# Attention inside a two-layer kernel: another order of TensorE's work in a step, and a later transpose of the maxima

## What was changed

In a step, TensorE's order was: first half of the maxima, score 0, second half of the maxima, score 1, values, scores 2 and 3. It becomes: first half, scores 0 and 1, values, second half, scores 2 and 3. VectorE's transpose of a block's maxima stood behind the first step of the next block; it now stands in that block's second step, between the two reductions. The last block's transpose stays behind the last step. Here u is the step in the block, and b the block.

```diff
                 for half in range(2):
+                    if (u, half) == (1, 1) and b > 0:
+                        turn(b - 1)
                     dve.wait_ge(mx_ready, 2 * g + half + 1)
                     v.tensor_reduce(mx[:, b % 2, 2 * u + half:2 * u + half + 1],
...
             for g in range(STEPS):
                 maxima(g)
                 b = g // TC
-                if g % TC == 0 and b > 0:
-                    turn(b - 1)
                 if g % TC == 3 and b % H == 8 and b > H:
                     invert(b // H - 1)
...
                 if i + LEAD < STEPS:
                     maxima_half(i + LEAD, 0)
                 scores(i, 0)
-                if i + LEAD < STEPS:
-                    maxima_half(i + LEAD, 1)
                 scores(i, 1)
                 if i >= 2:
                     weigh_values(i - 2)
+                if i + LEAD < STEPS:
+                    maxima_half(i + LEAD, 1)
                 scores(i, 2)
                 scores(i, 3)
```

## What the kernel has to compute

```python
qkv = x @ wqkv.T + bqkv
q, k, v = jnp.split(qkv, 3, axis=-1)
q = q.reshape(B, S, H, dh).transpose(0, 2, 1, 3)
k = k.reshape(B, S, H, dh).transpose(0, 2, 1, 3)
v = v.reshape(B, S, H, dh).transpose(0, 2, 1, 3)
scores = jnp.einsum('bhqd,bhkd->bhqk', q, k) / jnp.sqrt(jnp.float32(dh))
attn = jax.nn.softmax(scores, axis=-1)
ctx = jnp.einsum('bhqk,bhkd->bhqd', attn, v)
```

## The kernel as it stood

| what | value |
|---|---|
| time, median of 3 runs | 1180.73 us (1179.65 to 1182.09) |
| span of the profiled execution | 1179.7 us |
| TensorE busy | 1101.7 us, 93% |
| VectorE busy | 909.8 us, 77% |
| ScalarE busy | 814.9 us, 69% |
| GpSimd busy | 347.7 us, 29% |
| VectorE, reductions to maxima, 512 | 593.9 us, mean 1212 ns |
| ScalarE, exponentials, 1,024 | 559.1 us, mean about 604 ns |
| TensorE, idle before scores, for ScalarE, 100 to 680 us | 266.4 us |
| TensorE, idle before maxima, for VectorE, 100 to 680 us | 97.0 us |

### Its profile

One profiled execution on the slowest core, in us unless ns is written; L12 is line 12 of the kernel. 1 busy time (PEld: TensorE's weight loads), 2 busy tenths in 40 slices (PEclk: granted clock), 3 DMA queues, 4 the chain that ended last, 5 costly groups with the idle time before them and its releaser, 6 DMA issues.

```text
span 1179.7 us, 19442 instructions
## 1 busy us (share of the span) xinstructions
PE 1101.7 (93%) x6337; PEld 446.2 (38%) x6337; DVE 909.8 (77%) x1413; ACT 814.9 (69%) x1512; POOL 347.7 (29%) x852
## 2 busy tenths in 40 slices
PE   5979999999999999999999999999999988899990
PEld 2412222222222222222222235444444453799990
DVE  3589999999999999999999964433334878856665
ACT  2668888888888888888888874433333665345554
POOL 0366654225322253222322212000000000647662
PEclk9779999999999999999999999999999989999995
DMA  3313322032200222100201025110000000557764
GB/s 114 137 31 79 79 78 64 29 88 56 57 29 30 71 64 56 40 29 30 69 30 40 29 73 222 50 36 18 18 18 18 10 28 8 176 191 234 239 190 123
DMA packets 65495, 87.87 MB, mean 74 GB/s; under 512 B 28578, under 2 KB 39818, under 8 KB 64882
## 3 DMA queue, kind: packets, MB, share of 16 engines
q1 hardware_dynamic: 52434, 70.94, 18.9%
q0 software_dynamic: 10208, 13.45, 4.9%
q10 hardware_dynamic: 2758, 2.28, 0.6%
HBM read 60.83 MB, written 25.76 MB: 73 GB/s over the span
## 4 chain that ended last, share of the span: by engine, by line
PE 39%; issue 34%; POOL 19%; DVE 4%; DMA 2%; ACT 2%; POOLq 0%; SPq 0%; ACTq 0%; DVEq 0%
PE PS L1767 9%; PE PS L1757 9%; PE PS L1960 7%; POOL neg_m L643 6%; POOL big L456 4%; PE PS L1970 3%; POOL big L474 2%; PE PS L1532 1%; DVE mx L1079 1%; POOL m_cols L648 1%; POOL m_rest L649 1%; POOL m_cols L650 1%; POOL m_rest L651 1%; POOL m_cols L652 1%; PE PS L1916 1%
## 5 line engine op out<-in xcount | busy, mean ns | idle before, releaser
L1079 DVE TENSOR_REDUCE mx<-PS 128x1 f32<-128x1024 f32 x512 | 593.9, 1212 | 20.7 <-PE PS L1604 10.2
L1619 PE MATMUL PS<-big 59*128 59x512 bf16 x1024 | 294.9, 387 | 7.5 <-ACT xnT L814 1.8
L1604 PE MATMUL PS<-big 56*128 56x512 bf16 x1024 | 201.6, 385 | 16.3 <-DVE mx L1079 8.5
L814 ACT ACTIVATE xn<-PS 128x512 f32<-128x512 f32 x340 | 185.7, 604 | 27.0 <-PE PS L1619 27.0
L814 ACT ACTIVATE ctx_sb<-PS 128x512 f32<-128x512 f32 x344 | 187.8, 604 | 23.0 <-PE PS L1619 23.0
L814 ACT ACTIVATE xnT<-PS 128x512 f32<-128x512 f32 x340 | 185.6, 605 | 21.6 <-PE PS L1619 21.6
L1619 PEld LDWEIGHTS PS<-big 59*128 59x128 bf16 x1024 | 72.7, 93 | 322.1 <-ACT ctx_sb L814 97.1
L643 POOL TENSOR_SCALAR neg_m<-mx 128x1 f32<-128x1 f32 x256 | 68.9, 287 | 370.7 <-DVE mx L1079 370.7
L1209 DVE TENSOR_TENSOR ctx_sb<-big,PS 128x512 f32<-128x512 f32 x128 | 87.8, 687 | 116.3 <-PE PS L1767 70.4
L866 ACT ACTIVATE big<-PS,col_sb 128x512 f32<-128x512 f32 x128 | 87.8, 687 | 123.1 <-PE PS L1757 113.1
L702 POOL DMA_INDIRECT late<-xn_dram,gate_p x47 | 54.9, 1167 | 311.3 <-DVE gate_p L1410 274.3
(11 more groups left out here) (250 smaller groups left out, 1011.9 us busy)
## 6 DMA issues: line engine op xcount, KB each, us to landing
big<-in_w_in SPq DMA_DIRECT2D x47, 512.0 KB, 3.7
o_dram<-o_sum SPq DMA_DIRECT2D x64, 256.0 KB, 2.3
big<-parts_dram POOLq DMA_DIRECT2D x42, 128.0 KB, 4.6
w_bufs<-in_w SPq DMA_DIRECT2D x16, 256.0 KB, 2.6
big<-in_w_out SPq DMA_DIRECT2D x2, 2048.0 KB, 12.2
w_bufs<-o_dram SPq DMA_DIRECT2D x3, 1024.0 KB, 5.3
big<-parts_dram SPq DMA_DIRECT2D x62, 48.0 KB
big<-m_dram SPq DMA_DIRECT2D x128, 3.0 KB
```

The source lines that it names most:

```text
L814: nc.scalar.activation(probs[i % SLOTS][:, r, :], PS[:, SB + n % SLOTS, :], ACT.Exp, scale=DH ** -0.5).then_inc(exp_done, 1)
L1079: v.tensor_reduce(mx[:, b % 2, 2 * u + half:2 * u + half + 1], PS[:, MB + 2 * half:MB + 2 * half + 2, :].rearrange("p b n -> p (b n)"), AX ...
L1604: mm = pe.matmul(PS[:, MB + 2 * half + k, :], q_all[rows_of, h, t * P:(t + 1) * P], k_all[rows_of, h, half * CH:(half + 1) * CH], start=Tr ...
L1619: pe.matmul(PS[:, SB + n % SLOTS, :], k_all[rows_of, h, at:at + P], q_all[rows_of, h, qc * CH:(qc + 1) * CH], start=True, stop=True).then_ ...
```

## Expected

The prediction took a loop through ScalarE, not VectorE, to bound the attention steps. Its one counted term, 248 steps x 0.16 us = 40 us slower, stood behind a forecast of 1219 us, range 1196 to 1238 us.

## On the chip

Change in run time: +4.7%.

The changed kernel takes 1237.67 us (median of four runs, 1237.39 to 1239.67) for 1181.41 us of the kernel before in the same comparison: a ratio of 1.0473, 95% interval 1.0451 to 1.0494, about 56 us slower. The profiled execution has a span of 1235.8 us for 1179.7 us. No instruction was added or taken away (19,442 in both), so no work was added: the same work waits longer.

What follows compares the result with a forecast made beforehand.

Steps and rivals of the forecast that it cites:

- The loop: Plain attention steps: a loop through ScalarE sets 2.39 us; the second maximum, hidden before, joins it, making 2.61 us.
- 0.16 us a step: 248 attention steps: slowdown counted from the mean step of 2.45 us, 40 us in all.
- not counting 0.22: Attention steps: in one of four, ScalarE's output copy already delays score 2's exponential, overlapping the maximum pair's 0.22 us.
- VectorE is not the limit: Plain attention steps: VectorE, 96% busy, does not set the period; two reductions fit in 2.26 us, under 2.39 us.
- The rival: Attention steps: VectorE limits; saving its 0.29 us wait gives about 2.35 us, 25 us less, 1156 us; faster: 0.13.
- The rows of maxima: Blocks after the later transpose: rows still land before their block needs them, by about 1 us.

## Afterwards

### Why the prediction was right on the loop and missed the rows

**The loop: right.** The prediction said that the step's length is set by a loop (score 2, its exponential, score 1 of the next step in the freed bank, values, score 2), that the second maximum stood hidden in TensorE's wait for ScalarE, and that the change puts it on the loop. It said 2.61 us a step; a plain step takes 2.61 us for 2.39 us, and a block of four steps 10.43 us for 9.76 us. This is the main cause of the slowdown: with the new order alone, the transpose left where it was, the kernel took 1223.76 us for 1182.19 us, a ratio of 1.0359 and 42 us. The prediction's 0.16 us a step, 40 us, was right (a block of four grew by 0.67 us), and so was its reason for not counting 0.22: one step in four, the one with ScalarE's copy of an output, already took 2.59 us before, and takes 2.61 us like the others after. With the pair one score later, behind score 2 and off the loop, plain blocks went back to 9.76 us and the kernel to 1192.18 us. The figures do not quite add up, though: 1180.7 + 40 is 1220.7 us and not the forecast 1219 us.

**VectorE is not the limit: right.** The rival was that VectorE, busy 96% before, sets the time, so that relieving it would gain 25 us. With each reduction halved, from 1.2 to 0.7 us, the changed kernel's plain block kept its 10.43 us. The late transpose with the old order left plain blocks at 9.76 us, so VectorE's waits for GpSimd had not been paid for either; and with the second maximum served one score later still, the block was 9.76 us too. The margin in the kernel before was small: its reductions started 1.13 us apart where they followed each other without a wait (405.46 and 406.59 us, timeline), so two take 2.26 us of the step's 2.39 us. Halving them with the old order was not run. (The rival's own sum was loose: it names 0.29 us saved, but its 2.35 us a step is only 0.10 us under the mean.)

**The rows of maxima: wrong.** The step that failed is "the rows of maxima still land before their block needs them, by about 1 us", for which the prediction gave no row. With the transpose alone moved, and TensorE's order as before, the kernel took 1202.13 us, a ratio of 1.0191. Both changes together took some 14 us more than the order alone (1237.67 for 1223.76 us); that is the bulk of the distance from the forecast 1219 us to the measured 1237.67 us, which lies at the upper end of the range. That it lies within 1238 us at all is luck: no term of the sum allowed for late rows. With the order alone, no score waited for the rows; with both changes, scores waited 18 times, 31.5 us at their weight loads.

Behind 200 us of the span, where 11 of these waits and 21.3 us lie, the runs show why. The transpose now runs 1 us and more behind the end of GpSimd's split, and GpSimd issues its chunk loads in that gap. In 11 of the 14 later blocks that have such loads, the write of the maxima to DRAM took 3.3 to 6.0 us, for 1.4 us in 13 of the 14 before. That the loads delay the write was shown by issuing them some 4 us ahead of it instead of 1.4 us: it landed in under 1.8 us in 12 of the 14 blocks, though the transpose stood as late. In the two others it still took 4.0 and 5.1 us, beside the gather of a finished chunk's outputs. In the changed kernel, loads and gather meet there, and these two blocks are together 8.2 us longer than two plain ones; what the gather does of this was not set apart. The other 7 waits, 10.2 us, lie in the first head blocks, where the writes landed in 1.4 to 2.2 us; they came with the late transpose, and what else held the rows there stays open.

The Trainium skill, DMA: Bandwidth & Descriptors, section "Queues, rings and completion order", says that each DMA engine takes the queues it has work for in turn, a whole packet at a time. By that rule a small write on SyncE's queue shares the same engines with GpSimd's loads and pays for packets that are ahead of it. The trace agrees in kind: 1.42 us at a DMA share of 0.16, 4.17 us where the share began at 0.74. How many packets it waited for, no run here shows.

### What to carry to other kernels

Before moving an instruction in an engine's order, find the loop that sets the period, and look which of its waits hide other work: a pair of matmuls that is free inside a wait costs its 0.22 us in every step that nothing else was holding up, once it is moved behind that wait. An engine that is busy 96% need not be the one that sets the period; the test is whether its own work ever comes closer together than the period, as two reductions did here, 2.26 us apart in a step of 2.39 us. And when a change delays the issue of a small transfer, ask not only how much slack it has, but what other transfers start in the gap: the landing time measured at the old place does not move along with it.

### What the runs showed of the hardware

How long a small write takes to land depended here on its place behind larger loads. An 8 KB write beside two loads of 128 KB took 1.42 us when it was issued 0.34 us behind the start of their issue (kernel before), 4.17 us at 1.39 us behind (changed kernel), and 1.45 us at 4.05 us behind (loads ahead of the split). Within the changed kernel alone the order is the same: 1.44 us at 0.23 us behind, 3.3 to 4.2 us in the nine blocks at 1.4 to 2.3 us behind that had no gather beside them, and 1.42 us in the two blocks at 5.4 and 5.6 us behind. "Landing" is here the time until SyncE issued the reads that wait for the write.

A stall can cost more than itself. After the longest wait for rows in the changed kernel, TensorE's matmuls became longer for a while (timeline, and windows with the granted clock third from the end):

```profile
453.90 0.56 PE L1619 MATMUL PS<-big 59*128 59x512 bf16 x2 [3.38 <-DMA big<-m_dram]
454.39 1.93 PE L1631 MATMUL PS<-ctx_sb,v_cols 128*32 128x512 f32 x8
...
458.30 1.06 PE L1631 MATMUL PS<-xnT,v_cols 128*32 128x512 f32 x8
```

```profile
455.00:460.00 5.00, 4.86 (x31) 0.99 (x23) 2.75 (x4) 3.56 (x8) 4.67 (x7) 0.76 0.31 54
```

The granted clock averaged 0.76 of the full 2.4 GHz, so part of these 5 us ran at the lower level, 1.2 GHz. The values took 1.93 us for 1.07 us, and the step from 454.39 to 458.30 took 3.91 us for 2.61 us: 1.3 us more, on top of the 3.9 us waited. In the run with the chunk loads ahead of the split, 13 us that begin within a stall of 2.3 us had a mean clock of 0.61:

```profile
326.00:339.00 13.00, 11.52 (x56) 1.98 (x48) 9.55 (x10) 6.58 (x14) 3.80 (x14) 0.61 0.20 44
```

This holds two steps of 4.12 us, and explains most of its two blocks of 12.5 us. The Trainium skill, TensorE: Matmul & The Clock Gate, Part 1, says that the lower clock is the default state and that activity is what releases it; the trace agrees, since TensorE stood idle just before the matmuls of both stretches grew longer, and both end in steps of the usual 2.61 us without a change in the work.
